# One of the two context adds of a head pair on GpSimd, and the exponential queued earlier

### What is the reference?

```python
def reference(...):                      # x: (4, 4096, 2048)
    xn = _layernorm(x)
    qkv = einsum('nlck,cki->nlci', xn.reshape(N, L, 32, 64), Wqkv) + bqkv
    q, k, v = split(qkv, 3)
    scores = einsum('nlcd,nled->nldce', q, k) / 8
...
    # As the kernel computes it, elementwise with tokens along the free axis:
    # for each channel c: E = exp(q_c[d] * k[e]); Z = sum of E; ctx += E * (v_c / Z)
...
    s = ctx @ Wout + bout
    g = silu(((silu(xn @ w_gate * s_gate)) * (xn @ w_up * s_up)) @ w_down * s_down)
    return x + s * g
```

### What does the change do?

The exponential is emitted in `att_pair_fm`, right after the product, instead of in `att_pair_tree`. In `att_pair_back` GpSimd adds the two halves, in place, and VectorE adds (for the first pair: copies) the result into `ctx_s`, where VectorE added each half by itself before.

```diff
@@ att_pair_fm / att_pair_tree
-            sl_E[sl0].wrote(tE)
-            sl_E[sl0 + 1].wrote(tE)
-            pair_st[(ti, i)] = (tE, ev2, sl0)
-
-        def att_pair_tree(ti, i):
-            tE, ev2, sl0 = pair_st.pop((ti, i))
             tX = P.op("scalar", lambda e, ev=ev2: e.activation(ev, ev, AF.Exp), deps=[tE])
             sl_E[sl0].wrote(tX)
             sl_E[sl0 + 1].wrote(tX)
-            exp_toks = [tX, tX]
+            pair_st[(ti, i)] = [tX, tX]
+
+        def att_pair_tree(ti, i):
+            exp_toks = pair_st.pop((ti, i))
@@ att_pair_back
-            for h in (0, 1):
-                ev = E_s[:, (sl0 + h) * CH * TA:(sl0 + h + 1) * CH * TA]
-                if i == 0 and h == 0:
-                    tc = P.op("vector", lambda e, ev=ev: e.tensor_copy(ctx_s[:], ev),
-                              deps=[tt_] + sl_ctx.wdeps())
-                else:
-                    tc = P.op("vector", lambda e, ev=ev: e.tensor_tensor(ctx_s[:], ctx_s[:], ev, ALU.add),
-                              deps=[tt_])
-                sl_E[sl0 + h].read(tc)
-                sl_ctx.wrote(tc)
+            ev_h0 = E_s[:, sl0 * CH * TA:(sl0 + 1) * CH * TA]
+            ev_h1 = E_s[:, (sl0 + 1) * CH * TA:(sl0 + 2) * CH * TA]
+            th_ = P.op("gpsimd", lambda e: e.tensor_tensor(ev_h0, ev_h0, ev_h1, ALU.add),
+                       deps=[tt_])
+            sl_E[sl0].wrote(th_)
+            sl_E[sl0 + 1].read(th_)
+            if i == 0:
+                tc = P.op("vector", lambda e: e.tensor_copy(ctx_s[:], ev_h0),
+                          deps=[th_] + sl_ctx.wdeps())
+            else:
+                tc = P.op("vector", lambda e: e.tensor_tensor(ctx_s[:], ctx_s[:], ev_h0, ALU.add),
+                          deps=[th_])
+            sl_E[sl0].read(tc)
+            sl_ctx.wrote(tc)
```

### What did one profiled run look like?

How to read it: one execution, slowest core, us unless ns; L and a number is a source line. 1 busy time by engine, 2 the same in 40 slices (tenths; PEclk the granted TensorE clock), 3 DMA queues, 4 the chain that set the end, 5 groups by cost and what they waited for, 6 DMA issues and landing times.

```text
span 5931.3 us, 40925 instructions; the slowest of 8 cores (5892.9 to 5931.3 us)
## 1 busy us (share of the span) xinstructions
PE 3442.3 (58%) x13584; PEld 1338.6 (23%) x13584; DVE 4281.9 (72%) x7511; ACT 1742.7 (29%) x1537; POOL 204.3 (3%) x388
## 2 busy tenths in 40 slices
PE   3555536454555545455545374645555529898989
PEld 0011212121222212121212121212122113343433
DVE  1469898989889898989898989898988961111111
ACT  2223333333333333333333333333333320000000
POOL 0000000000000000000000000000000001111111
PEclk8777768677777777777767676867676769999999
DMA  2010000000000000010000000000000025656564
GB/s 93 29 44 23 26 21 26 22 26 25 29 20 27 28 20 30 17 34 19 29 21 26 22 26 21 26 22 24 27 28 20 20 82 185 203 186 207 186 210 169
DMA packets 184513, 341.51 MB, mean 58 GB/s; under 512 B 47472, under 2 KB 121328, under 8 KB 176112
## 3 DMA queue, kind: packets, MB, share of 16 engines
q0 software_dynamic: 51200, 218.13, 10.3%
q1 hardware_dynamic: 99312, 112.39, 5.9%
q10 hardware_dynamic: 33792, 8.39, 0.7%
HBM read 179.47 MB, written 58.72 MB: 40 GB/s over the span
## 4 chain that ended last, share of the span: by engine, by line
DVE 65%; PE 23%; issue 4%; DMA 4%; ACT 3%; SPq 1%; POOL 0%; DVEq 0%; ACTq 0%; POOLq 0%
PE pb L679 15%; DVE ctx_s L539 10%; DVE E_s L527 9%; DVE E_s L455 9%; DVE zt L475 6%; DVE Zall L498 4%; DVE zt L478 4%; DVE zt L519 3%; DVE zt L516 3%; PE pb L592 3%; DVE zt L480 3%; DVE abf L620 2%; PE pb L596 2%; DVE zt L445 2%; DVE zt L442 2%
## 5 line engine op out<-in xcount | busy, mean ns | idle before, releaser
L592 PE MATMUL pb<-xn,abf 128*128 128x512 bf16 x4096 | 1766.0, 431 | 1433.1 <-ACT abf L609 1352.0
L596 PE MATMUL pb<-xn,abf 128*128 128x512 bf16 x4096 | 1748.2, 427 | 30.1 <-ACT abf L614 0.3
L467 ACT ACTIVATE E_s<-E_s 128x4096 bf16<-128x4096 bf16 x256 | 926.0, 3617 | 1537.6 <-DVE E_s L455 1535.4
L679 PE MATMUL pb<-xn,abf 128*128 128x512 bf16 x4096 | 947.5, 385 | 124.9 <-DMA xn<-fuse_d 105.3
L592 PEld LDWEIGHTS pb<-xn,abf 128*128 128x128 bf16 x4096 | 439.0, 107 | 2060.2 <-ACT abf L609 1390.4
L698 DVE SCALAR_TENSOR_TENSOR abf<-abf 128x512 bf16<-128x512 bf16 x64 | 44.3, 692 | 933.8 <-ACT abf L693 933.8
L539 DVE TENSOR_TENSOR ctx_s<-ctx_s,E_s 128x2048 bf16<-128x2048 bf16 x496 | 607.7, 1225 | 17.0
L596 PEld LDWEIGHTS pb<-xn,abf 128*128 128x128 bf16 x4096 | 438.9, 107 | 765.4 <-issue 238.2
L527 DVE TENSOR_TENSOR E_s<-zt,E_s 128x4096 bf16<-128x4096 bf16 x256 | 586.8, 2292 | 8.8
L455 DVE TENSOR_TENSOR E_s<-zt,k_sb 128x4096 bf16<-128x4096 bf16 x256 | 586.6, 2291 | 8.8
L679 PEld LDWEIGHTS pb<-xn,abf 128*128 128x128 bf16 x4096 | 385.3, 99 | 686.8 <-issue 170.6
(11 more groups left out here) (55 smaller groups left out, 2120.9 us busy)
## 6 DMA issues: line engine op xcount, KB each, us to landing
abf<-wd_pk POOLq DMA_DIRECT2D x256, 512.0 KB, 3.8
abf<-wgu_pk POOLq DMA_DIRECT2D x64, 1024.0 KB, 4.8
fuse_d<-abf SPq DMA_DIRECT2D x256, 128.0 KB, 1.7
xn<-fuse_d SPq DMA_DIRECT2D x16, 2048.0 KB, 22.8
af<-x_fm SPq DMA_DIRECT2D x4, 4096.0 KB, 15.5
af<-x_fm SPq DMA_DIRECT2D x64, 256.0 KB, 3.2
y_fm<-af POOLq DMA_DIRECT2D x64, 256.0 KB, 2.6
s_d<-s_stage ACTq DMA_DIRECT2D x64, 128.0 KB, 2.0
```

The source lines that it names most:

```text
L467: tX = P.op("scalar", lambda e, ev=ev2: e.activation(ev, ev, AF.Exp), deps=[tE])
L592: mmg = P.op("tensor", lambda e, w=w_g, rv=rv, f=(chi == 0), l=(chi == CH - 1), b=gbank: e.matmul(pb[b][:, 0:TT], w, rv, start=f, stop=l), ...
L596: mmu = P.op("tensor", lambda e, w=w_u, rv=rv, f=(chi == 0), l=(chi == CH - 1), b=ubank: e.matmul(pb[b][:, 0:TT], w, rv, start=f, stop=l), ...
L679: mmt = P.op("tensor", lambda e, w=w, rv=rv, f=(m == 0), l=(m == M - 1), b=bank: e.matmul(pb[b][:, 0:TT], w, rv, start=f, stop=l), deps=de ...
```

### How fast was the old version?

| | before |
|---|---|
| median of 2 timed runs | 6142.44 us (6129.23 to 6155.64) |
| profiled execution, its time | 5933.47 us |
| its span, slowest core | 5931.3 us |
| VectorE (DVE) busy | 4281.9 us, 72% |
| TensorE (PE) busy | 3442.3 us, 58% |
| ScalarE (ACT) busy | 1742.7 us, 29% |
| GpSimd (POOL) busy | 204.3 us, 3% |
| chain that ended last | DVE 65%, PE 23%, issue 4%, DMA 4%, ACT 3% |

### What happened to the run time?

The kernel now needs 12.5% more time.

The changed kernel takes 6838.05 us in the median of 11 timed runs (6656.95 to 6872.14), against 6112.75 us in the median of 10 for the kernel before (5915.30 to 6155.64). The ratio is 1.1249, 95% interval 1.1227 to 1.1271: slower by 12.5%.

A forecast was written before the change was run, and what follows sets the result against it. VectorE was taken to set the pace between about 140 and 4,400 us. The terms -314 (adds removed), -190 (earlier exponential) and +1,152 (GpSimd's add) sum to +648 us, so 6,790 us, range 6,430 to 6,960.

The forecast's parts named there:

- The main cause: Attention pairs: VectorE's very next instruction reads GpSimd's new add, so its full duration stands on the path in 256 pairs.
- The adds removed, 314 us: Adds into the context on VectorE: 496 of 1.225 us become 240, so 314 us leave VectorE.
- An add of 4.3 us and 0.2 us for two handovers, 256 times, 1,152 us: GpSimd's new 128x2048 add in each pair, not overlapped: 256 x 4.5 us, adding 1,152 us.
- neither model: GpSimd add's duration: 2.8 us at the slow two-input rate, or 5.5 us if the inputs are read in turn.
- The opposite case: GpSimd adds as fast as VectorE, 1.225 us: 365 us against 504 saved, 6,003 us; chance of faster 0.06.
- The exponential queued first, a credit of 190 us: ScalarE at tile boundaries: exponential queued straight behind its product is over when VectorE comes; 190 of 204 us waits credited.

### Why was the prediction right?

It forecast a clearly slower kernel, 6,790 us with 6,430 to 6,960, and the median is 6,838. Its increase, +648 us, was measured as +739 us. The cause of the loss was right; that the size came so near was in part luck, as the terms below show.

**The main cause.** GpSimd's add stands wholly on VectorE's path. VectorE is the pacing engine of the attention stage (busy nine tenths of it before), and its very next instruction behind the one that feeds GpSimd reads GpSimd's result. In each of the 256 pairs VectorE stood 4.31 us for it, 1,104 us in all, to save 256 adds of 1.225 us, 314 us. That is a net 790 us, more than the 739 measured: the early exponential took off more (about 180 us) than weight loads that came late put back (about 150 us). With GpSimd's add cut to half its columns the add fell from 4.05 to 2.12 us, VectorE's waits for it by 495 us, 1.93 us a pair, and the attention stage ended 514 us earlier: the duration counts in full.

**The adds removed, 314 us.** Right: VectorE's busy time fell by 313 us (4281.9 to 3968.4), and the adds that are left still take 1225 ns each.

**An add of 4.3 us and 0.2 us for two handovers, 256 times, 1,152 us.** The add took 4.05 us and the handovers 0.25, the latter assumed without a row, and the waits were 1,104 us: this term was 48 us too large. The 4.3 us was an estimate between 2.8 us, from VectorE's slow rate, and 5.5 us, twice that. The add lies about halfway between them, so neither model is borne out, and the choice of a value near the true one was fortunate. The stated range was narrower than those two bounds, which give 6,410 and about 7,100 us. The Trainium skill (GPSIMD Engine Reference, section 3.1) gives 4.5 us for 2048 columns of fp32; the trace has 4.05 us for bf16, 10% less, and 3.3 times VectorE's 1.225 us for the same shape. The opposite case, GpSimd as fast as VectorE and a gain, is refuted by the 4.05 us.

**The exponential queued first, a credit of 190 us.** The mechanism is right and shown: with that part alone, both adds on VectorE, VectorE's wait for the exponential fell from about 200 to 3 us and the kernel took 5,748 to 5,767 us against 5,917, 164 us less in the median. That is less than the 194 us of waits that went: 14 us came back as longer gaps before the feed-forward's second operation, which both kernels with the early exponential have (26.4 us, 12.4 without it), and the rest lies outside this wait. So the 190 us were some 10 to 26 us too many even for the exponential alone. Inside the full change the wait fell only from 198 to 47 us, 151 us, while 109 us of new waits, for an eviction of the feed-forward, appeared.

**What the sum lacked: the weight loads.** The loads of the feed-forward's weights go out from the queue of the engine that was given the add. Before, GpSimd only waited for TensorE to free a weight buffer, and at one tile boundary the two loads went out 116 and 47 us before TensorE needed them. Now the loads for a new tile also stand behind the last add of the old one, and that add waits for VectorE. At the boundaries TensorE stood up to 19 us for weights (261 us in all on core 3), and the delay passed through ScalarE to VectorE. With all loads but the first two left out, the 109 us vanished, the 47 us fell to 3, and the attention stage ended 164 us earlier, 15 of them before the attention began: the late loads cost about 150 us. The prediction had no term for them. With GpSimd's add but the exponential in its old place the kernel took 6,878 us, 961 more than before: there the same late unit also pushes the exponential back, whose wait rose from 198 to 284 us. So the early exponential was worth 219 us beside GpSimd's add and 164 us without it.

The terms as measured on core 3, up to the last context add, which starts 754 us later: +1,086 for the add (the 1,104 less 18 us that VectorE idled before those instructions anyway), -314 for the adds removed, -151 for the exponential, +108 for the late unit, +14 in the gaps just named, +14 in the layer norm and -2 in the setup, 755 us. The layer norm's 14 us are not the change's: with GpSimd's add and the old exponential VectorE waited there 172.4 us, as before (172.3), and not 186.3. Of the 152 us of waits that were missing from the sum, the overestimated add hid 48, and the start from a time some 30 us above the later median of the same kernel (6,142 against 6,113) hid more.

Not tried: the same add with its reader emitted a pair later, which would give VectorE work during the add. It would need a third buffer, since the product of pair i+2 overwrites the halves that the reader of pair i still needs.

### What carries over to other kernels?

Moving an operation to an idle engine helps only if the busy engine has something to do between the instruction that feeds it and the one that reads its result; if the very next instruction reads it, compare its full duration plus the handovers (here 4.05 + 0.25 us) with what the busy engine saves (1.225 us). Look also at what else leaves from the queue of the engine that gets the work: the prefetches there were early only because that queue was otherwise empty. And measure two parts of one change apart: here one part alone was 2.8% faster, while the whole was 12.5% slower.

### What did the runs show of the hardware?

- GpSimd's two-input bf16 add took 4.05 us for 2048 columns and 2.12 us for 1024, on 128 partitions, while VectorE stood still: 1.89 ns a column and, by a straight line through the two, a start of 0.19 us. VectorE's took 1.225 us for 2048. So nearly all of the price is in the columns at these sizes.
- The handovers from VectorE to GpSimd and back cost 0.25 us together (VectorE idle 4.30 us around an add of 4.05 us).
- A weight load issued from GpSimd's queue waits there for the adds ahead of it: two loads went out at 2641.52 us, as the add before them ended, though TensorE's last matmul before had ended at 2587.21 us. The transfer itself took no longer (4.6 us from issue to landing, 4.8 before).
